# Splitting the 192-row contraction of an expert up-projection 128 + 64 instead of 96 + 96

## What was changed

The contraction of the up-projection is split into 128 rows and 64 rows. The 64-row part of W1 is laid out twice as wide by host layout: hidden values 0 to 383 on partitions 0 to 63, hidden values 384 to 767 on partitions 64 to 127. The turned rows' last 64 are copied to both partition halves of `gT`. So `up` issues 6 products of 128 rows, and then 6 of 64 rows that alternate between the two row halves of the array and between two PSUM banks. The bias leaves the product: GELU is called per block of 128 hidden values with b1 as per-partition bias (6 calls of 128x128 instead of 2 of 128x384), and b1 is loaded once. The copies of the turned rows move from ScalarE (one of 96x256) to VectorE (one of 128x128, two of 64x128). W1 of a tile is loaded as one transfer of 128 partitions in place of one of 96 partitions and one of a single row.

```diff
-        w1s = [x_mem[0:HALF + 1, 2 * i:2 * i + 2].rearrange("k a f -> k (a f)")[:, 0:2 * FFN]
-               .rearrange("k (a f) -> k a f", a=2) for i in range(2)]
+        w1s = [x_mem[:, 2 * i:2 * i + 2].rearrange("k a f -> k (a f)")[:, 0:FFN + FFN // 2] for i in range(2)]
+        b1_sb = sb("b1_sb", [128, EXPERTS * FT])
...
-        gT = sb("gT", [HALF + 1, 2, 128])
+        gT = sb("gT", [128, 2, 128])
...
-                    sp.dma_start(w1s[t.par][0:HALF], w1[bass.ds(e, 1)].rearrange("e k c f -> (e k) c f"))\
+                    sp.dma_start(w1s[t.par], w1[bass.ds(e, 1)].rearrange("e k f -> (e k) f"))\
                         .then_inc(w1_in[t.par], 16)
-                    sp.dma_start(w1s[t.par][HALF:HALF + 1, 0, :], b1[bass.ds(e, 1), :]).then_inc(w1_in[t.par], 16)
...
-                for k in range(2):
-                    mm = pe.transpose(t3_ps[0:HALF, k * 128:(k + 1) * 128],
-                                      xg[t.par][:, k * HALF:(k + 1) * HALF], ident)
-                mm.then_inc(gt_mm, 1)
+                pe.transpose(t3_ps[:, 0:128], xg[t.par][:, 0:128], ident)
+                pe.transpose(t3_ps[0:DIM - 128, 128:256], xg[t.par][:, 128:DIM], ident).then_inc(gt_mm, 1)
...
                     for i in range(FH):
                         f = hb * FH + i
-                        for k in range(2):
-                            kr = HALF + 1 - k
-                            mm = pe.matmul(h_ps[t.par][hb][:, i * TILE:(i + 1) * TILE],
-                                           w1s[t.par][0:kr, k, f * 128:(f + 1) * 128], gT[0:kr, k, :],
-                                           start=(k == 0), stop=(k == 1))
-                    mm.then_inc(up_mm, 1)
+                        pe.matmul(h_ps[t.par][hb][:, i * TILE:(i + 1) * TILE], w1s[t.par][:, f * 128:(f + 1) * 128],
+                                  gT[:, 0, :], start=(i == 0), stop=False, skip_group_check=True)
+
+                for i in range(FH):
+                    for hb in range(2):
+                        r = slice(hb * 64, hb * 64 + 64)
+                        mm = pe.matmul(h_ps[t.par][hb][:, i * TILE:(i + 1) * TILE],
+                                       w1s[t.par][r, FFN + i * 128:FFN + (i + 1) * 128], gT[r, 1, :],
+                                       start=False, stop=True, skip_group_check=True)
+                        if i == FH - 1:
+                            mm.then_inc(up_mm, 1)
...
+                e = act.value_load(eid[0:1, bass.ds(t.n, 1)], min_val=0, max_val=EXPERTS - 1)
                 at_least(act, down_mm, t.n - 1)
                 for hb in range(2):
                     act.wait_ge(up_mm, 2 * t.n + 1 + hb)
-                    act.activation(hT[t.par][:, hb * FH:(hb + 1) * FH, :].rearrange("p f t -> p (f t)"),
-                                   h_ps[t.par][hb][:, 0:FH * TILE], ACT.Gelu).then_inc(gelu_done, 1)
-
-            def copy_rows(t):
-                act.wait_ge(gt_mm, t.n + 1)
-                at_least(act, up_mm, 2 * t.n)
-                act.copy(gT[0:HALF, :, :].rearrange("k a t -> k (a t)"), j_ps[0:HALF, 0:256]).then_inc(gT_done, 1)
+                    for i in range(FH):
+                        f = hb * FH + i
+                        ins = act.activation(hT[t.par][:, f, :], h_ps[t.par][hb][:, i * TILE:(i + 1) * TILE], ACT.Gelu,
+                                             bias=b1_sb[:, bass.ds(e * FT + f, 1)])
+                    ins.then_inc(gelu_done, 1)
...
+            def copy_rows(t):
+                dve.wait_ge(gt_mm, t.n + 1)
+                at_least(dve, up_mm, 2 * t.n)
+                dve.tensor_copy(gT[:, 0, :], j_ps[:, 0:128])
+                for r in (slice(0, DIM - 128), slice(DIM - 128, 128)):
+                    last = dve.tensor_copy(gT[r, 1, :], j_ps[0:DIM - 128, 128:256])
+                last.then_inc(gT_done, 1)
...
             def tile_body(tile):
+                if (t := tile(1)) and not is_first(t):
+                    copy_rows(t)
                 if t := tile(-1):
                     e = dve.value_load(eid[0:1, bass.ds(t.n, 1)], min_val=0, max_val=EXPERTS - 1)
                     dve.wait_ge(down_mm, t.n + 1)
```

More of the change, by code:

```diff
@@ L347, in build @@
         consts_in, gb_in, wq_in, w2_in = sem("consts_in"), sem("gb_in"), sem("wq_in"), sem("w2_in")
+        b1_in = sem("b1_in")
         wt_in_sem = [sem(f"wt_in{c}") for c in range(CHUNKS)]
@@ L442, in load_second_layer @@
                     sp.dma_start(b2_sb[:], b2.unsqueeze(0).to_broadcast([128, EXPERTS, DIM])).then_inc(w2_in, 16)
+                    sp.dma_start(b1_sb[:], b1).then_inc(b1_in, 16)
                 width = EXPERTS * FT * DIM // W2_PARTS
@@ L730, in turn_rows @@
                 at_least(pe, gT_done, t.n)
-                for k in range(2):
-                    mm = pe.transpose(t3_ps[0:HALF, k * 128:(k + 1) * 128],
-                                      xg[t.par][:, k * HALF:(k + 1) * HALF], ident)
-                mm.then_inc(gt_mm, 1)
+                pe.transpose(t3_ps[:, 0:128], xg[t.par][:, 0:128], ident)
+                pe.transpose(t3_ps[0:DIM - 128, 128:256], xg[t.par][:, 128:DIM], ident).then_inc(gt_mm, 1)
             def up(t):
                 pe.wait_ge(gT_done, t.n + 1)
-                pe.wait_ge(w1_in[t.par], 32 * (t.half + 1))
+                pe.wait_ge(w1_in[t.par], 16 * (t.half + 1))
                 for hb in range(2):
@@ L892, in tile_body @@
                     gelus(t)
-                if t := tile(1):
-                    copy_rows(t)
+            act.wait_ge(eid_done, 1)
+            act.wait_ge(b1_in, 16)
             tiles_loop(act, tile_body)
@@ L1013, in _ @@
             dve.memset(oT[0:HALF, :, :], 0.0)
-            for x in (xnT, oT, gT):
+            for x in (xnT, oT):
                 dve.memset(x[HALF:HALF + 1, :, :], 1.0)
@@ L1285, in norm_rows @@
                     .then_inc(xg_done, 1)
+            def copy_rows(t):
[5 more added lines that the diff above has]
+                last.then_inc(gT_done, 1)
             for n in range(2):
                 norm_rows(fixed_steps(n, TILES)(0))
+            copy_rows(FIRST_BLOCK)
             dve.wait_ge(prob_placed, 1)
@@ L1376, in qkv_order @@
         return np.concatenate([q[..., :128], k[..., :128], q[..., 128:], k[..., 128:], v], axis=-1)
+    w1 = a["L0_ffn_W1"]
     return {
@@ L1389, in lay_out @@
         "brouter": a["L0_ffn_bs"],
-        "w1": np.ascontiguousarray(a["L0_ffn_W1"].reshape(EXPERTS, 2, HALF, FFN).transpose(0, 2, 1, 3)),
-        "b1": a["L0_ffn_b1"],
+        "w1": np.concatenate([w1[:, 0:128], np.concatenate([w1[:, 128:, 0:FFN // 2], w1[:, 128:, FFN // 2:]], axis=1)], axis=2),
+        "b1": np.ascontiguousarray(a["L0_ffn_b1"].reshape(EXPERTS * FT, 128).T),
         "w2": np.ascontiguousarray(a["L0_ffn_W2"].reshape(EXPERTS, FT, 128, DIM).transpose(2, 0, 1, 3)),
```

## The computation

```python
h = gelu(jnp.einsum('td,edf->etf', xt, W1) + b1[:, None, :], approximate=False)   # d = 192, f = 768, e = 8
y = jnp.einsum('etf,efd->etd', h, W2) + b2[:, None, :]
out = jnp.take_along_axis(y, routes[None, :, None], axis=0)[0]
out = out * prob_max[:, None]
```

## Where the time went without the edit

| what | value |
|---|---|
| time, median of 3 runs (lowest to highest) | 493.81 us (491.15 to 494.24) |
| the profiled execution: its time, its span in the trace | 495.21 us, 493.4 us |
| mean granted TensorE clock | 0.942 of full |
| TensorE busy | 443.8 us, 90% of the span |
| VectorE, ScalarE, GpSimd busy | 53%, 39%, 47% |
| chain that ended last: TensorE's share | 82%, of it up (L745) 18%, down (L756) 12%, turning rows (L732) 2% |
| up, matrix instructions in the whole kernel (L745) | 768 |
| down, matrix instructions (L756) | 384, mean 326 ns |
| GELU on 128x384 (L882), ScalarE | 64, mean 491 ns |
| copy of the turned rows, 96x256 (L888), ScalarE | mean 358 ns |

### Its profile

How to read it: one execution, slowest core, us unless ns; L and a number is a source line. 1 busy time by engine, 2 the same in 40 slices (tenths; PEclk the granted TensorE clock), 3 DMA queues, 4 the chain that set the end, 5 groups by cost and what they waited for, 6 DMA issues and landing times.

```text
span 493.4 us, 14443 instructions
## 1 busy us (share of the span) xinstructions
PE 443.8 (90%) x4538; PEld 419.6 (85%) x4539; DVE 260.7 (53%) x699; ACT 191.3 (39%) x489; POOL 231.7 (47%) x526
## 2 busy tenths in 40 slices
PE   4999999999996999999999970179999999999992
PEld 3789999999995888988898960169999999999992
DVE  5886565666643487888888858631222121212121
ACT  2324434343432577777777720022232222222220
POOL 3033333334332267777777752752444444454321
PEclk9999999999996699999999995569999999999997
DMA  8955665656532212222222312125556555656530
GB/s 223 305 199 191 195 215 192 196 197 206 166 116 67 76 51 81 78 79 80 80 76 75 82 45 67 45 70 140 156 167 165 156 162 142 182 145 179 142 103 6
DMA packets 34507, 65.38 MB, mean 133 GB/s; under 512 B 5047, under 2 KB 22903, under 8 KB 34475
## 3 DMA queue, kind: packets, MB, share of 16 engines
q1 hardware_dynamic: 31256, 58.99, 40.6%
q0 software_dynamic: 3072, 5.76, 4.1%
q10 hardware_dynamic: 146, 0.22, 0.2%
HBM read 52.66 MB, written 13.03 MB: 133 GB/s over the span
## 4 chain that ended last, share of the span: by engine, by line
PE 82%; DVE 5%; issue 4%; POOL 3%; DMA 2%; SPq 1%; ACT 1%; POOLq 0%; DVEq 0%; ACTq 0%
PE s_ps L745 18%; PE p_ps L756 12%; PE p_ps L648 9%; PE p_ps L598 8%; PE o_ps L555 6%; PE s_ps L555 6%; PE j_ps L686 6%; PE p_ps L659 4%; PE p_ps L604 4%; PE o_ps L674 3%; PE s_ps L632 2%; DMA w_sb<-wtok 2%; PE j_ps L732 2%; POOL tile_v L402 1%; PE j_ps L565 1%
## 5 line engine op out<-in xcount | busy, mean ns | idle before, releaser
L745 PE MATMUL s_ps<-gT,x_mem 97*128 97x128 f32 (+1 forms) x768 | 93.7, 279 | 0.9 <-ACT gT L888 0.9
L745 PEld LDWEIGHTS s_ps<-gT,x_mem 97*128 97x128 f32 (+1 forms) x768 | 92.3, 195 | 1.6 <-ACT gT L888 1.6
L882 ACT ACTIVATE qk_all<-s_ps 128x384 f32<-128x384 f32 x64 | 31.4, 491 | 114.8 <-PE s_ps L745 114.8
L1304 DVE TENSOR_TENSOR qk_all<-p_ps,b_sb 128x192 f32<-128x192 f32 x32 | 11.4, 358 | 115.2 <-PE p_ps L756 115.2
L756 PE MATMUL p_ps<-w_sb,qk_all 128*128 x384 | 67.5, 326 | 0.0
L756 PEld LDWEIGHTS p_ps<-w_sb,qk_all 128*128 128x128 f32 x384 | 61.6, 190 | 0.0
L648 PE MATMUL p_ps<-cst 128*128 128x128 f32 x384 | 49.6, 280 | 0.2 <-ACT emb L811 0.2
L648 PEld LDWEIGHTS p_ps<-cst 128*128 128x128 f32 x384 | 48.3, 196 | 0.6 <-ACT qk_all L803 0.5
L1046 DVE TENSOR_REDUCE sqr<-sq 121x128 f32<-121x1024 f32 x25 | 48.0, 1920 | 0.0
L921 POOL TENSOR_TENSOR pr<-pr,rden 128x588 f32<-128x588 f32 x32 | 37.9, 1185 | 17.7 <-DVE rden L1081 17.1
L993 POOL DMA_INDIRECT out<-qk_all,s_at x32 | 32.3, 1011 | 29.4 <-POOL s_at L990 29.4
(11 more groups left out here) (161 smaller groups left out, 756.2 us busy)
## 6 DMA issues: line engine op xcount, KB each, us to landing
x_mem<-w SPq DMA_DIRECT2D x32, 576.0 KB
x_mem<-xcol SPq DMA_DIRECT2D x25, 512.0 KB, 3.4
token_embed<-emb SPq DMA_DIRECT2D x24, 292.0 KB, 2.2
vb<-token_embed SPq DMA_DIRECT2D x64, 73.5 KB
w_sb<-w SPq DMA_DIRECT2D x24, 192.0 KB, 2.5
w_sb<-wtok SPq DMA_DIRECT2D x8, 336.0 KB, 6.3
token_rows<-row SPq DMA_DIRECT2D x64, 39.0 KB
hin<-token_embed SPq DMA_DIRECT2D x64, 38.3 KB
```

Source lines behind the costliest of these rows:

```text
L745: mm = pe.matmul(h_ps[t.par][hb][:, i * TILE:(i + 1) * TILE], w1s[t.par][0:kr, k, f * 128:(f + 1) * 128], gT[0:kr, k, :], start=(k == 0), ...
L882: act.activation(hT[t.par][:, hb * FH:(hb + 1) * FH, :].rearrange("p f t -> p (f t)"), h_ps[t.par][hb][:, 0:FH * TILE], ACT.Gelu).then_inc ...
```

## Timing with the edit

New time over old: 0.9897, so faster.

| | before | after |
|---|---|---|
| median of 22 runs each | 492.6 us (490.11 to 498.82) | 488.22 us (484.61 to 492.96) |
| ratio after to before, 95% interval | | 0.9897 [0.9871, 0.9924] |
| span of the profiled execution | 493.4 us | 487.5 us |
| first turning of rows to the end of the span | 170.05 us | 163.23 us |
| a steady tile of the expert stage (from the third up on), mean of 29 | 4.853 us | 4.614 us |

A forecast was written before the change was run, and what follows sets the result against it. TensorE was taken to bound the expert stage: up falling from 2.68 to 2.13 us cuts a tile from 4.85 to 4.30 us; 32 tiles save 17.6 us, less about 1 us at the start, giving 477 us, range 471 to 487.

The forecast's parts named there:

- full part of up: Expert stage, up: the 12 full instructions at 0.112 us each take 1.34 us.
- short part of up: Expert stage, up: 6 half-row products, staggered, take about 7 x 0.112 = 0.79 us.
- turning the rows: Expert stage, between up and down on TensorE: 0.22 us a tile.
- down: Expert stage, after turning the rows on TensorE: 1.95 us a tile.
- That TensorE sets the pace of this stage, and that GELU, VectorE and GpSimd fit beside it: Expert stage: other engines wait for TensorE; GELU 1.4 us, VectorE's copies about 0.7 us, GpSimd 4.14 us under 4.30 us.
- That short products on two row halves overlap: In up, a half-row product begins when the previous one's second instruction begins; up falls from 2.68 to 2.13 us.
- That these products can be put between full ones at no cost: In up, 0.79 us of short products plus 1.34 us of full instructions give 2.13 us, with no term for switching.
- That down and turning keep their durations: Expert stage: down stays at 1.95 us and turning at 0.22 us, within a tile of 4.30 us.
- That the start costs about 1 us: Where the expert stage's first tiles start, VectorE's three copies cost about 1 us in all.
- The other side that was named, 496 us if the halves do not overlap, with up at 2.68 us,: Rival in up: weight loads of 128 columns serialise the halves, later GELUs and copies add waits; no separate chance given.

## Afterwards

### Why the forecast of 477 us was too low, point by point

The forecast was 477 us, with a range of 471 to 487. The measured kernel takes 488.22 us against 492.6 us, a ratio of 0.9897 [0.9871, 0.9924]. The main cause of the gain: of up's contraction, split into 128 and 64 rows, the six 64-row products run two at a time, one on each row half of the array, so that 12 instructions take the time of 6. The main cause of its small size: every change between 128-row and 64-row products leaves TensorE without work, and the way there and back costs 0.34 us a tile, half of the 0.67 us that the overlap gains.

The sum of a steady tile, from the starts of TensorE's instructions:

| term | forecast | measured |
|---|---|---|
| full part of up | 1.34 us | 1.43 us |
| short part of up | 0.79 us | 0.87 us |
| turning the rows | 0.22 us | 0.27 us |
| down | 1.95 us | 1.95 us |
| what looped tiles take more in turning and down, mean of all 29 | 0 | 0.09 us |
| tile | 4.30 us | 4.61 us (before 4.85) |

- **That TensorE sets the pace of this stage, and that GELU, VectorE and GpSimd fit beside it: right for the steady tiles.** The six GELU calls take 1.66 us of a tile (1.4 estimated), VectorE's three copies take 0.78 us (0.7 forecast) and end 1.0 us before the next up starts, and nothing but TensorE's own instructions stands between two ups.
- **That short products on two row halves overlap: right, and more than forecast.** The forecast staggered them, seven steps of 0.112 us for six products. In the trace two start within 0.01 us of each other, and after the first pair the pairs follow at 0.112 us. Without any gap 12 short instructions would take 6 x 0.112 = 0.67 us, a saving of 0.67 us a tile against 12 in a row. With the same products grouped by row half instead of alternating, the short part took 1.19 us instead of 0.87, the tile 4.853 us, as before the change, and the kernel 496.51 us. So the gain is the overlap and not that a short product is cheap by itself. That the forecast of this term came close (0.79 us against 0.87) is in part luck: more overlap than assumed, and 0.20 us of gaps that it did not have.
- **That these products can be put between full ones at no cost: wrong, and this is the step that failed.** The sum had the spacing of 0.112 us everywhere and no term for a change of row size. The trace has 0.09 us more before the first short instruction, 0.10 us more between the first and the second pair, 0.10 us more before turning, and 0.05 us more within turning: 0.34 us a tile, 29 x 0.34 = 10 us over the steady tiles. With the short products issued over all 128 rows, in the same order and to the same banks, all four gaps vanished (full part 1.34 us, turning 0.22 us, tile 4.848 us), and the kernel took 497.03 us. With three changes to 64 rows a tile instead of one, up grew from 2.30 to 3.09 us, 0.39 us for each way there and back, and the kernel took 511.57 us. The Trainium skill, TensorEngine Tiling (Array Packing), section Key Properties, says of this that "Changing tiling mode (not just tile) drains the TensorE". The traces agree: the second start of the full part or of a pair behind a change comes after 0.21 us instead of 0.11, and it does so too where TensorE starts after a wait with no change of rows (0.213 us in the second up of the kernel before). The products of 97, 96 and 128 rows of the kernel before follow one another without such a gap. The forecast took its evidence of overlap from the attention's 32-row products; the same trace shows what stands behind them. The first 97-row product after them is followed after 0.27 us, the others after 0.17 us, in 28 of the 29 pairs of images where it stands right behind them, as it is in the three where it stands behind a wait. That was there to be read before the change.
- **That down and turning keep their durations: right in unrolled tiles, wrong in the loop by 0.09 us in the mean.** For down, TensorE's sequencer loads the number of the expert and computes addresses. Before the change no time was lost by that (all steady tiles took 4.85 us). With the short part finished sooner, down's first products came late in the looped tiles. With that load moved ahead of up, all tiles took 4.527 us and the stage was 2.4 us shorter. It needs both: with the load left where it was and up longer, the extra was gone too (short products over 128 rows, up 2.68 us; three changes of rows a tile, up 3.09 us). That matrix work in the queue covers the load when up is longer fits this, and was not measured apart.
- **That the start costs about 1 us: nearly right.** From the first turning of rows to the third up, the kernel with everything but the overlap (short products over 128 rows) took 1.3 us more than before: its first two ups wait 0.88 and 1.37 us for VectorE's copies, where ScalarE's had made them wait 0.46 us each.
- **The other side that was named, 496 us if the halves do not overlap, with up at 2.68 us,** is what the kernel took without overlap: 497.03 us, up at 2.68 us.

The account of the stage closes: a tile saves 0.67 us by overlap and loses 0.34 us by the switches and 0.09 us by the sequencer, which leaves 0.24 us, the difference of 4.853 and 4.614 us. Over 29 steady tiles that is 6.9 us; the start gives back 0.4 us on balance and the end gains 0.3 us, together the 6.8 us by which the stage is shorter. The forecast had 17.6 less 1 us. The time by its ratio is only 5.1 us shorter, so some 1.7 us went elsewhere; 0.9 us are seen in the profiles, ahead of 25 us, where the granted clock was 0.50 for 3.4 us in the kernel after and 1.00 in the kernel before. With the short products over 128 rows and with them grouped, the time grew by 3.2 and 3.1 us by the ratio and the stage by 1.1 and 2.2 us, so the same sign stands there. Whether this belongs to the change is open.

What TensorE waits for at the border itself (the 0.09 to 0.10 us before the first product of the other row size) was not measured apart; the lateness of the second start is that of any start after a wait. Nor was it tried to put the copies of the first two tiles earlier on VectorE.

### What to carry to other kernels

Products of 64 rows on two row halves must pay for the way there and back: here it costs 0.34 to 0.39 us, as much as three instructions of 128 columns, and a tile has just 0.67 us of overlap to win. Each pair saves 0.112 us, so by an estimate from these numbers it takes four pairs to pay for one way; with two pairs a way the kernel was slower than before (511.57 us). Put all short products of a stretch together, and alternate the row halves from one product to the next; grouping them by half lost the whole gain. When TensorE's work gets shorter, look at what its sequencer does between two products: a register load that was hidden may come to the surface. Here moving it ahead of up gave 2.4 us of the stage. And when a trace of the kernel before is the evidence that something overlaps, look in it also for what stands at the borders of the overlapping stretch.

### What the runs showed of the hardware that was not expected

- The gap is not only at the border. The first pair of short instructions is followed after 0.21 us, all later ones after 0.112 us, and the first full instruction after a short part shows the same. It is also what the first instruction after a wait shows: 0.213 us in the second up of the kernel before, where all rows are 96 or 97.
- Matrix instructions of different row halves do not start in the order in which they were issued. Grouped by half, three of the six instructions of the second half started before the last one of the first, and the first half's signal came with the ninth start of twelve.
- In code that no kernel here changes, the mean granted clock of TensorE from 155 to 190 us was 0.77 to 0.79 in three profiles and 0.90, 0.94 and 0.97 in the other three. The first turning of rows came at 317.6 us with 0.97 and at 324.6 us with 0.77, a difference larger than the whole effect of the change. The clock near the start adds to it: the profile with 0.90 had a mean of 0.57 from 19 to 31 us, and its first turning came at 323.3 us. So two single profiles are compared by the stage's own length, and whole times by many runs.
